# Subtracting the softmax maximum on DVE instead of POOL in a transformer block kernel

## The edit

The subtraction of the maximum, in place in the same buffer and with the same operands, is made by DVE instead of POOL. Its place in DVE's order: for tile 0 and tile 1 of a group directly behind the maximum, in the first group's tail or in stage y; for tiles 2 and 3 in stage x, behind the first gating and ahead of normalise_o (the reciprocal and o_t). ScalarE's wait is on the same semaphore.

```diff
@@ -968,12 +968,6 @@
                 for t in range(TILES):
                     pool.tensor_tensor(x_res[:, t, :], x_in[:, t, :], proj_b[:], ALU.add).then_inc(x_biased, 1)
 
-            def subtract_max(g, t):
-                pool.wait_ge(max_done, TILES * (g - 1) + t + 1)
-                s_v = s_sb[:, t % 2, :].rearrange("p (h k) -> p h k", h=HEADS)
-                pool.tensor_tensor(s_v, s_v, s_max[:, t % 2, :].unsqueeze(2).broadcast_to([P, HEADS, SEQ]),
-                                   ALU.subtract).then_inc(max_subtracted, 1)
-
             def x1_power(g, t):
                 n = TILES * g + t
                 pool.wait_ge(x1_squared, n + 1)
@@ -1013,8 +1007,6 @@
                     y_bias(m, t)
                     if t > 0:
                         x1_power(g, t - 1)
-                    if t + 1 < TILES:
-                        subtract_max(g, t + 1)
                     if more and t == 1:
                         x_power(g + 1)
                     g_second(m, 2 * t + 1)
@@ -1041,14 +1033,12 @@
                 x1_power(0, 2)
                 x1_power(0, 3)
                 v_cleared(3)
-                subtract_max(1, 0)
                 x_bias(1)
 
             def stage_y(g, more):
                 x1_power(g, TILES - 1)
                 if more:
                     x_bias(g + 1)
-                    subtract_max(g + 1, 0)
 
             pool.wait_ge(consts_ready, 1)
             x_power(0)
@@ -1249,6 +1239,13 @@
                 dve.wait_ge(s_masked, a + 1)
                 dve.tensor_reduce(s_max[:, t % 2, :], heads(s_sb[:, t % 2, :]), AX_X, ALU.max).then_inc(max_done, 1)
 
+            def subtract_max(g, t):
+                a = TILES * (g - 1) + t
+                dve.wait_ge(max_done, a + 1)
+                dve.tensor_tensor(heads(s_sb[:, t % 2, :]), heads(s_sb[:, t % 2, :]),
+                                  s_max[:, t % 2, :].unsqueeze(2).broadcast_to([P, HEADS, SEQ]), ALU.subtract)\
+                    .then_inc(max_subtracted, 1)
+
             def normalise_o(g, t):
 
                 n = TILES * g + t
@@ -1325,6 +1322,8 @@
                         x_clamp(g + 1)
                     gate_up(m, a)
                     gated(m, a)
+                    if 0 < t < TILES - 1:
+                        subtract_max(g, t + 1)
                     normalise_o(g, t)
                     if t > 0:
                         x1_clamp(g, t - 1)
@@ -1364,10 +1363,12 @@
                 h2_second(0)
                 scores_masked(1, 0)
                 scores_max(1, 0)
+                subtract_max(1, 0)
                 scores_masked(1, 1)
                 gate_up(0, 0)
                 gated(0, 0)
                 scores_max(1, 1)
+                subtract_max(1, 1)
 
             def stage_y(g, m, more):
                 x1_add(g, TILES - 1)
@@ -1386,10 +1387,12 @@
                 if more:
                     scores_masked(g + 1, 0)
                     scores_max(g + 1, 0)
+                    subtract_max(g + 1, 0)
                 y_add(m, 3)
                 if more:
                     scores_masked(g + 1, 1)
                     scores_max(g + 1, 1)
+                    subtract_max(g + 1, 1)
 
             heads_and_rows()
             cond_silu_()
```

## The program it belongs to

```python
def _attention(x, attention_mask, qkv_w, proj_w, proj_b):
    ...
    attn = jnp.einsum('bhnd,bhmd->bhnm', q, k) * HEAD_DIM ** (-0.5)
    mask = attention_mask[:, None, None, :]
    attn = jnp.where(mask == 0, -jnp.inf, attn)
    all_inf = jnp.all(attn == -jnp.inf, axis=-1, keepdims=True)
    attn = jnp.where(all_inf, 0.0, attn)
    p = jax.nn.softmax(attn, axis=-1)
    out = jnp.einsum('bhnm,bhmd->bhnd', p, v).transpose(0, 2, 1, 3).reshape(B, N, C)
    return out @ proj_w.T + proj_b

def _mlp(x, w1, b1, w2, b2):
    h = x @ w1.T + b1
    x1, x2 = jnp.split(h, 2, axis=-1)
    return jax.nn.silu(x1) * x2 @ w2.T + b2
...
x = x + _attention(_adaln(x, c, norm_w, scale_w, scale_b, shift_w, shift_b), attention_mask, qkv_w, proj_w, proj_b)
x = x + _mlp(_adaln(x, c, norm_w, scale_w, scale_b, shift_w, shift_b), mlp_w1, mlp_b1, mlp_w2, mlp_b2)
```

## The kernel as it stood

| what | value |
|---|---|
| time, median of 3 (range) | 284.88 us (283.55 to 285.68) |
| profiled execution: time, span | 283.36 us, 281.6 us |
| PE (TensorE matmul) busy | 263.8 us, 94% |
| DVE busy | 185.7 us, 66% |
| ACT (ScalarE) busy | 157.0 us, 56% |
| POOL busy | 98.7 us, 35% |
| POOL subtraction L974 | 12 passes, 22.9 us, mean 1911 ns |
| DVE maximum L1250 | 12 passes, median 1213 ns |
| ACT exponential L803 | 12 passes, median 1058 ns |
| group 1, 88 to 100 us: PE, DVE, POOL busy | 12.00, 10.59, 3.72 us |
| group 2, 154 to 162 us: PE, DVE, POOL busy | 8.00, 7.88, 4.77 us |
| group 2, end of stage y, 187 to 196 us: PE, DVE busy | 9.00, 3.72 us |

### Profiler output for the unedited kernel

How to read it: one execution, slowest core, us unless ns; L and a number is a source line. 1 busy time by engine, 2 the same in 40 slices (tenths; PEclk the granted TensorE clock), 3 DMA queues, 4 the chain that set the end, 5 groups by cost and what they waited for, 6 DMA issues and landing times.

```text
span 281.6 us, 7119 instructions
## 1 busy us (share of the span) xinstructions
PE 263.8 (94%) x3016; PEld 223.8 (79%) x3016; DVE 185.7 (66%) x286; ACT 157.0 (56%) x313; POOL 98.7 (35%) x96
## 2 busy tenths in 40 slices
PE   7996698879998979999999999999999999999995
PEld 7886586757866758889878788989787789988885
DVE  5832525874789967856478968654799865556653
ACT  4326544536856867553657877455566773145540
POOL 1247632621192464240326551602324642040000
PEclk9999658999999999999999999999999999999999
DMA  6241522000010000010200000100000000100002
GB/s 246 100 151 51 174 77 79 5 2 2 0 50 27 2 3 0 2 38 22 66 30 2 0 2 2 37 0 21 22 0 3 2 0 5 54 21 0 0 0 77
DMA packets 6655, 9.70 MB, mean 34 GB/s; under 512 B 992, under 2 KB 5344, under 8 KB 6624
## 3 DMA queue, kind: packets, MB, share of 16 engines
q1 hardware_dynamic: 6336, 8.70, 9.6%
q10 hardware_dynamic: 288, 0.56, 0.5%
HBM read 7.15 MB, written 2.10 MB: 33 GB/s over the span
## 4 chain that ended last, share of the span: by engine, by line
PE 59%; ACT 3%; issue 2%; DVE 2%; POOL 2%; ACTq 0%; DVEq 0%; POOLq 0%
PE ps_m L283 21%; PE ps_m L559 12%; PE ps_a L283 8%; PE ps_c L507 3%; PE ps_a L473 3%; PE ps_c L283 2%; PE ps_a L559 2%; PE ps_c L559 2%; PE ps_c L487 2%; PE ps_a L455 2%; PE ps_c L496 1%; PE ps_c L515 1%; PE ps_a L335 1%; ACT w_raw L811 1%; POOL s_sb L974 1%
## 5 line engine op out<-in xcount | busy, mean ns | idle before, releaser
L283 PE MATMUL ps_m<-h_hi,w_hi 128*128 128x512 f32 x116 | 49.6, 428 | 1.5 <-ACT gate L837 1.5
L283 PE MATMUL ps_m<-h_lo,w_hi 128*128 128x512 f32 x116 | 45.6, 393 | 0.0
L283 PE MATMUL ps_m<-h_hi,w_lo 128*128 128x512 f32 x116 | 45.5, 392 | 0.0
L843 ACT ACTIVATE g_hi<-gate 128x512 fp32r<-128x512 f32 x32 | 20.3, 634 | 37.5 <-DVE gate L1299 37.5
L974 POOL TENSOR_TENSOR s_sb<-s_sb,s_max 128x1024 f32<-128x1024 f32 x12 | 22.9, 1911 | 30.1 <-DVE s_max L1250 30.1
L1291 DVE SCALAR_TENSOR_TENSOR gate<-ps_m,vec,gate 128x512 f32<-128x512 f32 x28 | 20.9, 746 | 14.1 <-PE ps_m L283 11.5
L994 POOL TENSOR_TENSOR g_lo<-gate,g_hi 128x512 fp32r<-128x512 f32 x12 | 15.6, 1297 | 35.1 <-ACT g_hi L843 35.1
L559 PE MATMUL ps_m<-w_hi,g_hi 128*128 128x256 f32 x96 | 27.8, 289 | 0.0
L283 PEld LDWEIGHTS ps_m<-h_hi,w_hi 128*128 128x128 f32 x116 | 21.8, 188 | 7.3 <-ACT gate L837 1.9
L559 PE MATMUL ps_m<-w_lo,g_hi 128*128 128x256 f32 x96 | 27.0, 281 | 0.0
L559 PE MATMUL ps_m<-w_hi,g_lo 128*128 128x256 f32 x96 | 26.9, 281 | 0.0
(11 more groups left out here) (160 smaller groups left out, 639.0 us busy)
## 6 DMA issues: line engine op xcount, KB each, us to landing
w_raw<-weights SPq DMA_DIRECT2D x7, 512.0 KB, 4.3
x_in<-x SPq DMA_DIRECT2D x4, 512.0 KB, 4.0
out<-y SPq DMA_DIRECT2D x16, 128.0 KB, 1.8
s_sb<-mod_w ACTq DMA_DIRECT2D x1, 512.0 KB, 5.0
w_raw<-weights SPq DMA_DIRECT2D x1, 256.0 KB, 6.0
w_pr<-proj_w SPq DMA_DIRECT2D x1, 256.0 KB, 4.1
proj_b<-rows SPq DMA_DIRECT2D x1, 128.0 KB, 5.9
mlp_b<-rows SPq DMA_DIRECT2D x1, 128.0 KB, 4.5
```

The lines of the kernel that those rows point to most:

```text
L283: last = pe.matmul(dst, lhs[a][:, k, lhs_at], rhs[b][:, k, rhs_at], start=(k == 0 and (a, b) == PARTS[0]), stop=(k == n - 1 and (a, b) == ...
L843: act.activation(g_hi[:, j, :], gate[:, j % 2, :], ACT.Copy).then_inc(g_hi_done, 1)
```

## Timing with the edit

New time over old: 1.0063, so slower.

| | before | after |
|---|---|---|
| time, median of 20 runs each (range) | 283.75 us (281.17 to 287.49) | 284.75 us (283.24 to 286.99) |
| ratio, 95% interval | | 1.0063, 1.0033 to 1.0093 |
| second timing, median | 284.00 us (22 runs) | 285.10 us (11 runs) |
| ratio, 95% interval | | 1.0072, 1.0035 to 1.0110 |
| profiled execution: time, span | 283.36, 281.6 us | 286.73, 284.9 us |

The kernel became a little slower: 1.0 us by the medians of one timing, 1.1 us by those of the other. The ratios stand for more, 1.8 and 2.0 us, because they leave out runs over 1.5% above the fastest of the same kernel, and of the kernel before, which has the lowest single runs (280.55 us), that takes more. Both intervals lie above 1, in part for this reason. The first median of the kernel before, 284.88 us from three runs, lay 1.1 us above the one of twenty runs.

The account below looks back on a forecast made before the run. The prediction took TensorE to bound the kernel where the change acts. It summed 284.9 - 1.0 (group 1 gain) + 2.25 (tile 2 cost) + 0.2 (DVE nearly full at tile 3) = 286.3 us, range 283.8 to 288.8.

Parts of the forecast that it names:

- little change as the likeliest case: Whole kernel: time within 1% of the kernel before, chance 0.68; slower by over 1% 0.25, faster by over 1% 0.07.
- TensorE sets the end: Where the change acts, TensorE is busy 94% of the span; a DVE pass delays the end only where TensorE waits.
- For tiles 0 and 1 of groups 2 and 3 the passes were free: These passes fall into DVE's idle time at the end of one stage and the start of the next: no cost.
- tile 3, whose delay the product ahead of the projection covers: Tile 3 of each group: one more product ahead of the projection covers the delay of o_t.
- The cost for tile 2: Between gating and reciprocal, 0.53 us of slack for a 1.28 us pass: o_t 0.75 us later, 2.25 us in three groups.
- The gain in group 1: Two TensorE waits, 0.7 and 0.8 us, shrink without POOL's passes: 1.0 us taken of the 1.5.
- The o_t part: Group 1: TensorE's single 0.8 us wait for o_t, behind a DVE pass of 2.40 us beside POOL's subtraction, goes.
- The exponential part: Group 1: TensorE's 0.7 us wait for the first exponential, counted among the 1.5 us of waits that could shrink.
- The strongest way to a faster end: POOL slows DVE in more places, and group 1's 1.5 us gate wait closes: 283.3 us; no chance of its own given.
- DVE's full delay landing on tiles 2 and 3: DVE's whole 1.28 us lands on TensorE for these tiles: 289 us; no chance of its own given.
- +0.2: Tile 3, where DVE is nearly full: it may pass on 0.2 us more to TensorE.

## Afterwards

### Why the prediction was right, and where its terms were off

**The outcome and its cause.** Forecast was 286.3 us, 1.4 us above the first median of 284.9, with little change as the likeliest case; measured were 1.0 and 1.1 us more by the medians of two timings (ratios 1.0063 and 1.0072, both intervals above 1). Against the measured 284.75 us the forecast lay 1.55 us too high, and 1.1 us of that is its starting point: the median of twenty runs of the kernel before was 283.75 us. From the last TensorE step that the change cannot move (the scores of group 1's tile 1) to the end of the span, the kernel before took 206.48 us and the kernel after 207.31, and this stretch is the measure of what follows. The main cause of this 0.83 us is the subtraction for tile 2 of each group, which DVE makes between the gating and the reciprocal: it makes o_t, the scaled output that the projection reads, late for TensorE, 1.25 us in three groups. With these three of the twelve passes back on POOL that stretch was 206.31 us, shorter than in the kernel before. The four timed runs of that kernel do not show it (median 286.32 us against 284.29 before). With one more pass back on POOL, the first of group 1, it was 205.89 us, and the median of twelve runs was 283.64 us against 285.10 for the kernel after.

**TensorE sets the end, and DVE's added 11.3 us of busy time cost little.** Right. With the passes of tiles 0 and 1 back on POOL, and so half of DVE's new work gone, the stretch grew to 207.97 us. For tiles 0 and 1 of groups 2 and 3 the passes were free, as forecast: TensorE's lateness changed by 0.06 us ahead of group 2, where it changed by 0.12 with these passes on POOL, and by nothing ahead of group 3. The same holds for tile 3, whose delay the product ahead of the projection covers: 0.02 us.

**The cost for tile 2: 2.25 us forecast, 1.25 us measured.** The mechanism was right, the term was mis-sized. The forecast put the whole delay of o_t, 0.75 us, on TensorE in each group. The trace of group 2 shows two parts that swallow half of it. The pass took 1.22 us, not the 1.28 estimated for it, and successive DVE instructions overlap by 0.08 us (gating at 154.58 for 0.69, subtraction at 155.19). TensorE began the sums at 152.57 before and at 155.05 after, and the reciprocal began 0.76 us behind that before (153.33) and 1.28 us after (156.33), so it was 0.52 us late. And TensorE's idle time of 0.17 us ahead of the projection was read as a wait for o_t. But before the change o_t had ended at 155.60, 0.24 us ahead of the weight load at 155.84, as its row in the timeline of DVE before shows:

```profile
155.18 0.42 DVE L1261 TENSOR_TENSOR o_t<-ps_c,sum_inv 128x256 f32<-128x256 f32 x1
```

After the change the load came 0.06 us behind o_t. So 0.18 us of slack stood behind that row, and the idle time grew by 0.34, not by 0.75. Group 1 lost 0.15 us more at the next gate (idle time 1.62 us instead of 1.47).

That the pass has 1.22 us on DVE agrees with the Trainium skill, VectorE: DVE Perf Modes, on the extra latency of operations from SBUF: the page has a formula for a float32 tensor_tensor add, (N + 151) / 0.96 ns. As an estimate for the 1024 elements of this subtraction it makes 1224 ns, where the trace has a median of 1222.

**The gain in group 1: 1.0 us forecast, 0.54 us measured, and made of other parts.** The forecast took 1.0 us of two waits, 0.8 us for o_t and 0.7 us for the first exponential. The o_t part came as read: the gating of tile 0 that took 2.40 us takes 0.69, and TensorE is 0.93 us earlier by it. The exponential part did not. TensorE's 0.7 us wait for the first exponential went, 0.2 us for the masking came, and the transposes began half a microsecond earlier. But DVE's subtraction for tile 0 stands ahead of the masking of tile 1 and the first gating, so ScalarE came later to the next gate. TensorE stood 0.7 us for it and reached the sums 0.39 us late. With that one pass and those of tile 2 on POOL, the start of group 1 was no longer late and the stretch to the end was 205.89 us, 1.4 us below the kernel after.

**Why the gating had taken 2.40 us.** It reads two inputs from SBUF, and POOL's subtraction had begun 0.05 us ahead of it. It finished 0.55 us behind the end of POOL's pass (84.60 us). Given the kernel after and a POOL pass of the same shape on a buffer that nobody reads, the gating took 1.71 us and again ended 0.55 us behind POOL's pass, while the instruction ahead of it, with one input in PSUM, kept its 0.75 us beside the same pass. By the Trainium skill, SBUF — State Buffer, section "Who interferes with whom", a DVE instruction with two SBUF inputs contends with a GpSimd (POOL) instruction that reads SBUF, the one that comes second stands still for the whole of the other, and a DVE instruction with at most one SBUF input, outside the 2-port modes, does not contend. The traces agree in both halves.

**The strongest way to a faster end** (more places slowed by POOL, and the 1.5 us wait for the gate in group 1 closing) did not come. In the second gating the freed time is 2.0 us in all, 1.7 of it in that one instruction, and the wait for the gate in group 1 went from 1.5 to 1.6 us. What DVE does behind the late o_t came 0.51 us later, counted from tile 1's sums (93.48 us before, 95.41 after). That holds for its g_lo, the low part of the gate (99.73 before, 102.17 after), and the POOL pass that ScalarE needs for the next gate ended 1.15 us behind DVE's g_lo both times. Timelines of POOL, before and after:

```profile
100.18 1.39 POOL L994 TENSOR_TENSOR g_lo<-gate,g_hi 128x512 fp32r<-128x512 f32 x1
```

```profile
102.31 1.70 POOL L988 TENSOR_TENSOR g_lo<-gate,g_hi 128x512 fp32r<-128x512 f32 x1
```

DVE's full delay landing on tiles 2 and 3, the other extreme, did not come either. It was put at 289 us, which its terms do not give: six passes of 1.28 us less the gain of 1.0 make 291.6 us.

**Two errors partly balanced.** Forecast were +2.25, -1.0 and +0.2; the traces show +1.25, -0.54 (0.93 less 0.39) and about +0.1 in small steps. The cost was 1.0 us too high and the gain 0.5 us too high, so that the sum, 1.45 against 0.83, fits better than its largest term. That part is luck.

**What stays open.** The mean granted clock of the first part differs from run to run (0.79, 0.63 and 0.73 between 24 and 56 us in a trace of the kernel before and two of the kernel after), and the part ahead of the change's reach took 75.12, 77.59 and 76.0 us in them. The medians, 1.0 and 1.1 us apart, leave 0.2 to 0.3 us beside the 0.83 of the stretch, and the ratios leave about 1 us. With only one trace of the kernel before, the marks cannot say more. Whether the change lengthens the first part at all, or this is spread of runs, is not settled.

### What to carry to other kernels

When work moves to another engine, look up what it lands ahead of in that engine's order: of twelve passes here one paid (0.93 us), one cost 0.39 us, seven were free or nearly so, and three stood just ahead of what the bottleneck waits for and made the loss (1.25 us). Don't push such a pass further back unseen: with the subtractions of tiles 2 and 3 behind o_t the kernel took 4.6 us more from the mark to the end, since ScalarE's whole queue came late. And a short idle time with a releaser's name beside it is not always a wait for it: compare the end of the operand with the start of its reader (0.24 us of slack here, behind an idle time of 0.17).

### What the runs showed of the hardware

The hold between POOL and DVE works both ways. With a spare POOL pass put into the kernel after, that pass, 1.90 us alone, began 0.13 us behind a DVE subtraction with two SBUF inputs, took 2.87 us and ended 1.78 us behind it. A DVE g_lo of 0.69 us that came next took 2.39 us and ended 0.54 us behind the pass. These two meetings cost TensorE 1.6 us in group 1; a single one, with the gating, cost 0.25 us in groups 2 and 3. Counted from a fixed TensorE step, two traces of the same kernel agreed within 0.1 us over 207 us, while the part ahead of it, with its changing clock, differed by 1.6 us: that is how effects of 0.4 us could be read at all where single runs of one kernel spread by up to 7 us.
